# Maxima 24 steps ahead, their turn two steps later, rows of the shift sent by GpSimd, and batch 1 projected in three fp32r passes

### Which function is being tuned?

```python
def _L0_xattn_ref(x, context, w_qkv, w_proj, b_proj):
    qkv = (x @ w_qkv.T).reshape(B, N, 3, H, D).transpose(2, 0, 3, 1, 4)
    q, k, v = (qkv[0], qkv[1], qkv[2])
    kv = context.reshape(B, N_c, 2, H, D).transpose(2, 0, 3, 1, 4)
    extra_k, extra_v = (kv[0], kv[1])
    k = jnp.concatenate([extra_k, k], axis=2)
    v = jnp.concatenate([extra_v, v], axis=2)
    attn = jnp.einsum('bhnd,bhmd->bhnm', q * scale, k).astype(jnp.float32)
    attn = jax.nn.softmax(attn, axis=-1).astype(dtype)
    out = jnp.einsum('bhnm,bhmd->bhnd', attn, v)
    out = out.transpose(0, 2, 1, 3).reshape(B, N, C)
    return out @ w_proj.T + b_proj
...
def _L0_ffn_ref(x, router_w, w1, w2, bias):
    scores = jax.nn.softmax(xf @ router_w, axis=-1)
    expert_weights, top_experts = jax.lax.top_k(scores, TOP_K)
    for k in range(TOP_K):
        y = _dispatch_compute(xf, top_experts[:, k].astype(jnp.int32), w1, w2, capacity)
        out = out + y * expert_weights[:, k][:, None]
    return out.reshape(sl, bs, hs) + bias
...
x = x + jnp.tanh(g_xattn[0]) * _L0_xattn_ref(_layernorm(x, axis=-1), ctx_2048, ...)
x = x + jnp.tanh(g_ffn[0]) * _L0_ffn_ref(_layernorm(x, axis=-1), ...)
```

### What does the change do?

The lead of the maxima is 24 steps where it was 26. The turn of a group's maxima comes at step 9 of the group before, not 7. GpSimd issues the four DMAs of the shift's rows itself, after it has cut them; SyncE issued them. Batch 1 is projected from high and low parts in three fp32r passes, with units of maxima between its products; the weights are cut before the loop, by ScalarE and GpSimd. In each group the first values product moves from the third step to the fourth, behind that step's scores. Several routing steps move within their period. For the last batch GpSimd cuts the second piece of expert 1's w1 ahead of the residual. Buffers w_qkv and xnT take another place in SBUF.

```diff
-LEAD = 26
+LEAD = 24
...
-    if 2 <= c <= STEPS + 1:
+    if 2 <= c <= STEPS + 1 and s != 2:
+        if s == 3:
+            yield "values0", 0
         yield ("values0", "values1")[c % 2], (s // 2 - 1) % KT
...
-    if s == 7 and g + 1 < NGROUP:
+    if s == 9 and g + 1 < NGROUP:
         yield "turn_max", g + 1
...
-CUT_W_AT = 12
-ROUTE_AT = {9: ["attn_t0"], 10: ["attn_t1"], 11: ["proj0"], 13: ["proj1"], 14: ["stats0"], 16: ["stats1"],
-            18: ["variance", "norm"], 24: ["x1_t0"], 25: ["x1_t1"], 27: ["router"], 28: ["router_t"], 30: ["top2"],
-            32: ["expert_of"], 33: ["softmax"], 34: ["ranks"], 36: ["gates"], 40: ["scatter0", "scatter1"], 51: ["residual"]}
-LATE_ROUTE_AT = {9: ["attn_t0"], 10: ["attn_t1"], 11: ["proj0"], 13: ["proj1"], 38: ["stats0", "stats1"],
-                 39: ["variance", "norm"], 44: ["x1_t0"], 46: ["x1_t1"], 47: ["router"], 49: ["router_t"],
+ROUTE_AT = {9: ["attn_t0"], 10: ["attn_t1"], 11: ["proj0"], 13: ["proj1"], 22: ["stats0"], 25: ["stats1"],
+            26: ["variance", "norm"], 35: ["x1_t0"], 36: ["x1_t1"], 38: ["router"], 39: ["router_t"], 40: ["top2"],
+            42: ["expert_of"], 43: ["softmax"], 44: ["ranks"], 46: ["gates"], 48: ["scatter0", "scatter1"],
+            57: ["residual"]}
+LATE_ROUTE_AT = {9: ["attn_t0"], 10: ["attn_t1"], 11: ["proj0"], 13: ["proj1"], 40: ["stats0", "stats1"],
+                 41: ["variance", "norm"], 46: ["x1_t0"], 47: ["x1_t1"], 48: ["router"], 49: ["router_t"],
                  50: ["top2"], 52: ["expert_of"], 53: ["softmax"], 54: ["ranks"], 55: ["gates"], 56: ["scatter0", "scatter1"],
                  62: ["residual"]}
...
+            def shift_rows(n):
+                pool.wait_ge(shift_done, n + 1)
+                hold(7)
+                g = n % G
+                for i in range(NPART):
+                    for half in range(2):
+                        row = half * HALF + KROWS + i
+                        pool.dma_start(q6[row:row + 1, HG // 2 * g:HG // 2 * (g + 1), :].bitcast(F32)
+                                       .rearrange("o j (q t) -> o (j q) t", t=P),
+                                       neg_parts[half * 8:(half + 1) * 8, i, :].bitcast(F32)).then_inc(shift_in[g], 16)
...
             pool.wait_ge(xn_done, 1)
             cut_ctx(0)
             pool.memset(v_ones[:, :, :, D:2 * D], 1.0)
+            pool.wait_ge(w_cut, 1)
+            pool.tensor_tensor(w_qkv_lo[:, :, :], w_qkv[:, :, :], w_qkv_hi[:, :, :].bitcast(F32),
+                               ALU.subtract).then_inc(w_cut, 1)
             cut_ctx(1)
...
             cut_qk(1, 0)
             turn.step()
             cut_max()
+            shift_rows(0)
             cut_qk(1, 1)
...
-                            pool.wait_ge(pv_done, pv.at(-1 - 2 * KT))
+                            pool.wait_ge(pv_done, pv.at(-2 * KT))
...
                             pool.wait_ge(shift_in[(n - 1) % G], (i + ((n - 1) // G + 1)) * (2 * 16 * NPART))
                             cut_max()
+                            shift_rows(n)
...
                         elif what == "residual":
+                            if n == B - 1:
+                                cut_w1(1, 1)
                             hold(5)
...
-            cut_w1(1, 1)
             pool.wait_ge(res_out, B * 16)
...
                 copy_qk(0, m, bank(4 + n)).then_inc(hi_done, 1)
+                if m == 1:
+                    act.wait_ge(w_in, 16)
+                    act.activation(w_qkv_hi[:, :, :], w_qkv[:, :, :], ACT.Copy).then_inc(w_cut, 1)
...
-                copy_xnT(k, bank(6 + k)).then_inc(xnT_done, 1)
+                act.activation(xnT_hi[:, k, :], bank(6 + k), ACT.Copy).then_inc(xnT_done, 1)
...
+            def cut_xnT(k):
+                dve.wait_ge(xnT_done, 2 + k + 1)
+                dve.tensor_tensor(xnT_lo[:, k, :], bank(6 + k), xnT_hi[:, k, :].bitcast(F32), ALU.subtract) \
+                    .then_inc(xnT_cut, 1)
...
             row_max(1)
+            row_max(2)
             cut_first(3, 5, 4)
-            for u in range(2, LEAD):
+            for u in range(3, LEAD):
                 row_max(u)
-                if u == 7:
+                if u in (7, 8):
+                    cut_xnT(u - 7)
+                if u == 12:
                     link(moments(others[QT:], lambda t: x_sb[:, t, :]))
-                if u == 9:
+                if u == 14:
...
                 xn_whole, xn_low = xnT_hi[:, k, :], xnT_lo[:, k, :]
-                return [(whole, xn_whole), (whole, xn_low), (low, xn_whole)]
+                return [(whole, xn_whole), (low, xn_whole), (whole, xn_low)]
...
+            def qk_and_units(m, out):
+                for k in range(2):
+                    mm = pe.matmul(out, w_qkv[:, k, m * P:(m + 1) * P], xnT[:, k, :], start=(k == 0), stop=(k == 1))
+                    if k == 1:
+                        mm.then_inc(qkv_ready, 1)
+                    units(1)
+            def qk_parts_and_units(m, out):
+                for k in range(2):
+                    for i, (w, xn) in enumerate(parts_of(k)):
+                        if m == 0 and i == 2:
+                            pe.wait_ge(xnT_cut, k + 1)
+                        mm = pe.matmul(out, w[:, m * P:(m + 1) * P], xn, start=(k == 0 and i == 0),
+                                       stop=(k == 1 and i == 2))
+                    if k == 1:
+                        mm.then_inc(qkv_ready, 1)
+                    units(1)
+            def v_parts_and_units(j, out):
+                terms = parts_of(0) + parts_of(1)
+                for t in range(2):
+                    at = slice((2 * j + t) * P, (2 * j + t + 1) * P)
+                    for i, (w, xn) in enumerate(terms):
+                        mm = pe.matmul(out[:, t * C:(t + 1) * C], xn[:, at], w[:, 2 * C:3 * C], start=(i == 0),
+                                       stop=(i == len(terms) - 1))
+                    if t == 1:
+                        mm.then_inc(qkv_ready, 1)
+                    units(1)
+            def v_and_units(j, out):
+                for t in range(2):
+                    for k in range(2):
+                        mm = pe.matmul(out[:, t * C:(t + 1) * C], xnT[:, k, (2 * j + t) * P:(2 * j + t + 1) * P],
+                                       w_qkv[:, k, 2 * C:3 * C], start=(k == 0), stop=(k == 1))
+                    if t == 1:
+                        mm.then_inc(qkv_ready, 1)
+                    units(1)
...
             pe.wait_ge(six_act, 4)
             pe.wait_ge(six_dve, 2)
             units(2)
-            product_qk(3, bank(5)).then_inc(qkv_ready, 1)
-            units(2)
-            for j in range(2):
-                product_v(j, bank(6 + j)).then_inc(qkv_ready, 1)
-                units(2)
+            qk_and_units(3, bank(5))
+            v_and_units(0, bank(6))
+            v_and_units(1, bank(7))
             pe.wait_ge(xn_done, 2)
-            pe.wait_ge(v_out, 2)
             for k in range(2):
+                pe.wait_ge(v_out, k + 1)
                 turn_x(k, bank(6 + k)).then_inc(xnT_ready, 1)
-            units(2)
+                units(1)
             pe.wait_ge(xnT_done, 4)
+            pe.wait_ge(w_cut, 2)
             for half in range(2):
                 pe.wait_ge(lo_done[half], 2)
-            for m in range(3):
-                if m == 2:
-                    pe.wait_ge(hi_done, 4 + 1)
-                product_qk(m, bank(4 + m % 2)).then_inc(qkv_ready, 1)
-                units(2)
-            units(1)
+            qk_parts_and_units(0, bank(4))
+            qk_parts_and_units(1, bank(5))
+            pe.wait_ge(hi_done, 4 + 1)
+            qk_parts_and_units(2, bank(4))
             pe.wait_ge(hi_done, 4 + 2)
-            product_qk(3, bank(5)).then_inc(qkv_ready, 1)
-            units(2)
+            qk_parts_and_units(3, bank(5))
             turn_max(0)
-            product_v(0, bank(6)).then_inc(qkv_ready, 1)
-            units(1)
+            v_parts_and_units(0, bank(6))
+            pe.wait_ge(misc_free, 1)
+            v_parts_and_units(1, bank(7))
             pe.wait_ge(hi_done, 4 + 3)
-            for _ in range(2):
-                keep_busy(2, bank(4))
-                units(1)
-            pe.wait_ge(misc_free, 1)
-            product_v(1, bank(7)).then_inc(qkv_ready, 1)
             for _ in range(LEAD - unit.n):
                 keep_busy(2, bank(4))
                 units(1)
```

More of the change, by code:

```diff
@@ L95, in steps_at @@
         yield "ctx_v", CTX_V_AT[c]
-    if c == CUT_W_AT:
-        yield "cut_w", 0
     if c == WEIGHTS_AT:
@@ L201, in build @@
         with ExitStack() as early:
[L202 to L205, removed]
             w_qkv_lo = sb("w_qkv_lo", [P, 2, 3 * C], F32R, early)
             xnT_hi = sb("xnT_hi", [P, 2, T], F32R, early)
+            ctxk = sb("ctxk", [P, 2, T], F32, early)
         w1_raw = [sb("w1_raw0", [P, 2, F], F32)]
@@ L222, in build @@
         v_ones = sb("v_ones", [P, KT, H, 2 * D], F32, phase1)
+        with ExitStack() as early:
```

(15 more changed lines are left out.)

### What did one profiled run look like?

The page is one execution under the profiler, slowest core; times in us unless marked ns, Lnnn a source line. Parts: engine busy times, 40 slices in busy tenths (PEclk is TensorE's granted clock), DMA queues, the critical chain, the costliest instruction groups (busy, mean ns, idle before and its releaser), DMA issues.

```text
span 673.3 us, 13077 instructions
## 1 busy us (share of the span) xinstructions
PE 640.1 (95%) x4986; PEld 383.0 (57%) x4986; DVE 483.6 (72%) x723; ACT 439.0 (65%) x783; POOL 270.5 (40%) x346
## 2 busy tenths in 40 slices
PE   8989999999999999999999999998699999999993
PEld 7536333334444334444334434466599899989983
DVE  7888999997788997778998895225835644654550
ACT  1423888887677887677887787764625744764550
POOL 6062636011351740260710320275845466347533
PEclk9999999999999999999999999999989999999998
DMA  7699669753129632119854000070554535545012
GB/s 255 222 174 222 201 110 198 134 111 58 63 89 143 144 71 33 64 66 121 216 117 54 1 2 2 9 242 16 179 127 133 167 65 149 164 114 126 9 18 31
DMA packets 49280, 74.42 MB, mean 111 GB/s; under 512 B 6796, under 2 KB 32501, under 8 KB 49224
## 3 DMA queue, kind: packets, MB, share of 16 engines
q1 hardware_dynamic: 42504, 64.05, 40.0%
q0 software_dynamic: 6720, 9.61, 7.2%
HBM read 46.86 MB, written 27.36 MB: 110 GB/s over the span
## 4 chain that ended last, share of the span: by engine, by line
PE 82%; DVE 9%; ACT 4%; issue 3%; POOL 1%; POOLq 0%; DVEq 0%
PE ps L1544 20%; PE ps L1564 18%; PE ps L1738 13%; PE ps L1750 12%; DVE mx L1101 3%; PE ps L1422 2%; PE ps L1382 2%; PE ps L1450 2%; PE ps L1608 2%; ACT pexp L927 2%; PE ps L1431 1%; DVE hid_lo L1333 1%; PE ps L1574 1%; PE ps L1437 1%; PE ps L1599 1%
## 5 line engine op out<-in xcount | busy, mean ns | idle before, releaser
L1101 DVE TENSOR_REDUCE mx<-ps 128x1 f32<-128x1024 f32 x256 | 310.7, 1223 | 34.6 <-PE ps L1382 33.3
L927 ACT ACTIVATE pexp<-ps 128x512 f32<-128x512 f32 x512 | 277.8, 596 | 52.7 <-PE ps L1544 45.6
L1544 PE MATMUL ps<-q,k 50*128 50x512 f32 x512 | 186.5, 443 | 2.4 <-DVE qk L1081 1.3
L1382 PE MATMUL ps<-k,q 48*128 48x512 f32 x512 | 183.5, 444 | 3.3 <-DVE mx L1101 3.3
L1564 PE MATMUL ps<-pexp,v_ones 128*32 128x256 f32 x2048 | 163.4, 391 | 3.8 <-ACT o_t L933 3.3
L1544 PEld LDWEIGHTS ps<-q,k 50*128 50x128 f32 x512 | 76.7, 184 | 91.4 <-ACT pexp L927 53.9
L1564 PEld LDWEIGHTS ps<-pexp,v_ones 128*32 128x32 f32 x2048 | 40.8, 107 | 95.4 <-issue 72.2
L999 ACT ACTIVATE hid<-ps 128x512 f32<-128x512 f32 x64 | 38.4, 600 | 75.5 <-PE ps L1738 69.0
L1382 PEld LDWEIGHTS ps<-k,q 48*128 48x128 f32 x512 | 75.6, 184 | 12.3 <-DVE mx L1101 7.9
L1750 PE MATMUL ps<-w_hi,hid_hi 128*128 128x256 f32 x256 | 74.2, 290 | 5.3 <-DVE hid_lo L1333 5.3
L1333 DVE TENSOR_TENSOR hid_lo<-hid,hid_hi 128x512 fp32r<-128x512 f32 x64 | 51.8, 812 | 36.7 <-ACT hid_hi L1001 36.7
(11 more groups left out here) (195 smaller groups left out, 840.3 us busy)
## 6 DMA issues: line engine op xcount, KB each, us to landing
w_raw<-w SPq DMA_DIRECT2D x16, 1024.0 KB, 7.5
k<-k_parts SPq DMA_DIRECT2D x90, 128.0 KB, 5.2
q<-q_parts SPq DMA_DIRECT2D x90, 64.0 KB, 4.8
xe<-slot_rows SPq DMA_DIRECT2D x9, 518.0 KB, 4.5
slot_rows<-empty SPq DMA_DIRECT2D x16, 259.0 KB, 4.5
ctxk<-ctx_kT SPq DMA_DIRECT2D x4, 512.0 KB, 7.3
v_stash<-ctx_v SPq DMA_DIRECT2D x4, 512.0 KB, 8.4
k_parts<-ctx_hi SPq DMA_DIRECT2D x4, 512.0 KB, 3.9
```

The lines of the kernel that those rows point to most:

```text
L927: act.activation(buf[:, 2 * pair + j, :], scores_bank(st.n), ACT.Exp).then_inc(exp_done, 1)
L1101: dve.reduce_max(mx[:, u // SLOTS_PER_GROUP % 2, at:at + 1], bank(2 * (u % 2), 2).rearrange("p a t -> p (a t)"), AX_X).then_inc(max_done, 1)
L1382: mm = pe.matmul(bank(2 * (u % 2) + at), q6[rows, col, qt * P:(qt + 1) * P], k6[rows, col, at * 512:(at + 1) * 512], start=True, stop=True)
L1544: pe.matmul(scores_bank(st.n), k6[rows, col, kt * P:(kt + 1) * P], q6[rows, col, :], start=True, stop=True).then_inc(st_ready, 1)
```

### How long did it take before?

| what | value |
| --- | --- |
| time, median of 3 runs | 675.08 us (674.89 to 675.95) |
| the profiled execution's own time | 674.98 us |
| its span, mean granted TensorE clock | 673.3 us, 0.99 |
| busy over the span: PE, DVE, ACT, POOL | 640.1, 483.6, 439.0, 270.5 us |
| PE and DVE busy from 20 to 40 us | 18.66 and 18.53 of 20 us |
| PE and DVE busy from 40 to 60 us | 18.04 and 15.38 of 20 us |
| PE busy from 100 to 400 us | 293.2 of 300 us |
| a warm-up fill of two small matmuls, in the chain of waits | 0.64 us |
| a low part cut from PSUM by VectorE (128x512), in the chain | 0.70 us |

### What did the forecast say?

TensorE and VectorE were taken to share the pace before the main loop. The terms summed as 675.1 - 5 - 1 - 0.5 + 0.7 = 669.3 us, 8 times in 10 between 665 and 673.5.

### Did it help?

Slower: a run takes 4.4% more time than it did.

The changed kernel took 706.6 us (median of 4 runs, 699.93 to 715.51) against 674.99 us before (median of 4): the ratio is 1.0437, with a 95% interval of 1.0403 to 1.0472. It is slower by 4.4%, and 669.3 us had been forecast. The profiled execution was the fastest, 699.93 us with a span of 698.2 us, so the traces compared here differ by 24.9 us and the medians by 31.6 us.

A forecast was written before the change was run, and what follows sets the result against it.

The forecast's parts named there:

- The loop begins at 56.4 us, 5 us earlier: Before the main loop: TensorE loses 5.7 us of work, VectorE is done at about 56 us; 5 us gained.
- Rows of the shift that arrive late, as the way to be slower: At the loop's group boundaries: a wait of 0.8 us at 15 of them, 12 us, giving 681 us; slower had chance 0.09.
- 1 us gained from the values moved behind the next scores: In the loop: most of 12 waits for the output copy, 3.3 us, end, but one step lacks values; 1 us gained.
- 0.5 us gained from the routing in other stretches: In the loop: the weight cut leaves GpSimd's loop and routing steps move into other stretches; 0.5 us gained.
- The lead's two units come back for 0.7 us: In the loop: the two units of maxima removed from the start are done there instead; 0.7 us lost.
- The residual behind a piece of w1 is worth 0: For the last batch: the residual moved behind a piece of w1 is off the path; 0 us.

### Why was the prediction wrong?

Forecast were 669.3 us, 5.8 us faster; measured were 706.6 us, 31.6 us slower (24.9 us in the traced run). **The main cause is the lead of 24 steps together with TensorE's clock.** With the shorter lead, VectorE's last two maxima (2.5 us) stand two steps later, the normalisation chain of the third batch (6 us) follows them, and the copy of the last output's transpose, fixed at step 233, stands behind both. TensorE needs the bank that this copy frees: it idled 2.41 us at 422 us (0.43 us before), its granted clock went to half from 424.0 to 478.6 us, and the last two groups of the loop took 69.4 us where they had taken 44.5. Setting the lead alone back to 26 took the kernel to 677.9 us, and in its trace the wait and the half clock there were gone and the two groups took 44.7 us. The place of the chain was not enough by itself: put back two steps in the changed kernel it left 705.7 us, and put two steps later in the kernel before it left 674.4 us. Leaving the delay as it was and running eight warm-up matmuls (2 us) in the idle time took the kernel to 686.8 us, and the two groups to 47.2 us. So of the 24.9 us that the two groups lost, 22.3 are the clock and some 2.6 the delay. The rest of the trace nearly cancels: 8.3 us lost earlier in the loop, 8.2 us gained behind it.

Step by step:

- *The loop begins at 56.4 us, 5 us earlier.* TensorE was ready at 56.4 us. The sum was right, in part by luck: a three-pass product took 1.80 us, split in two halves by units, where 1.6 had been counted, and what that lost was made up by TensorE's waits for maxima, 3.3 us before and 0.6 us after, which had not been counted. VectorE was counted at 1.18 us a maximum and done at about 56 us; its maxima took 1.2 to 1.3 us (5.12 us for four before) and ended at 57.6 us, without a wait of TensorE for them. But the loop began at 57.7 us, since the rows of the shift landed 6.45 us after their issue, and 6.8 us at half clock followed. By the third step behind the first group all of the gain was gone (84.26 us against 84.33).
- *Rows of the shift that arrive late, as the way to be slower.* It happened, in another shape: three waits of 4.1 us together, not 15 of 0.8. Issue by GpSimd was no slower than by SyncE (2.0 to 2.4 us for four rows against 2.73). Late were the landings, 6.45 us behind the issue for the first wait and 4.5 us for the longest, with the DMA engines at or near their full share. Whether SyncE's transfers would have landed sooner is not known: the trace before has no landing time for them, and the old issuer was not run in the changed kernel. The longest wait, 1.81 us at 104 us, came behind the cut of a context at step 8, which waited for its load until 92.7 us; the turn stood at step 7 ahead of it before, and at step 9 it stands behind it in GpSimd's order.
- *1 us gained from the values moved behind the next scores.* The 3.3 us of waits went to zero, and a group with no other work took 20.87 us where it took 20.80. The gain was 0: the waits were not what set the pace there.
- *0.5 us gained from the routing in other stretches.* The stretches of the two batches with the moved routing became 2.7 and 2.8 us longer. In the third group of a batch TensorE was busy 20.9 and VectorE 20.8 of 21.4 us, and the router's products and the top-two work landed there: the group took 24.5 us. With the routing put back at its earlier steps the first of these batches took 2.0 us less, so the term should have been a loss of about 2 us a batch. In the second batch of that run rows of the shift that came late hid the effect.
- *The lead's two units come back for 0.7 us.* This is the step that failed. It priced the two units by their time and did not ask what stands behind VectorE's last maximum: a chain, and a copy whose place was fixed.
- *The residual behind a piece of w1 is worth 0.* The stretch that holds it became 8.2 us shorter, the largest gain of the change. Before, the residual (2.42 us) and the cut of w1 (4.66 us) on GpSimd ran beside three subtractions of VectorE of 0.69 us each, which took 9.66 us; TensorE idled 4.82 us and had 6.8 us at half clock. After, they do not meet, and the wait and the half clock are gone. This was read from the two traces and not run by itself. The Trainium skill, "SBUF — State Buffer", section "SBUF: two separate sides", says that VectorE with two SBUF inputs and GpSimd lock one port pair against each other for a whole instruction; the stretched subtractions of the trace agree.
- *No price was put on the clock at all.* The trace before showed the pattern, 4.82 us of idle time and a granted clock of 0.91 over the window from 460 to 500 us.

What stays open is what length of idle time takes the clock down. The traces of the change and its variants have 12 waits of 1.29 us and more from the first step of the loop on, and with 11 of them the clock went to half (a wait of 1.81 us at 104 us passed without); behind 0.45 us at 440 us it fell in one traced run and stayed in three others with the same wait. A wait of 1.40 us ahead of the loop, at 46 us, passed at full clock in the kernel before, and in the same kernel with only the normalisation later the clock went to half there for 3.4 us. And how long the half clock lasts goes with the work: with maxima in the steps it came back in 6.8 to 17 us, and in the last steps, which have none, it stayed down until the loop ended, though TensorE was busy nearly throughout. That the thinner work of the last steps holds the clock down is likely, but no run varied it; by itself it did not take the clock down in the kernel before, nor in the traced run with the lead of 26. The Trainium skill, "TensorE: Matmul & The Clock Gate", Part 1, says that "the default state is throttled, and activity releases the throttle". The trace agrees in part: the clock came back under work each time, but for 54.6 us a row of TensorE that reads fully busy did not bring it back. Not shown is whether the lead of 24 alone, in the kernel before, would have done the same; and with the lead back at 26 two of eight runs still took 691 us or more, at a mean clock of 0.962 and 0.967. Also open is the loss of the median against the profiled run of the change (6.7 us): of the other runs of the change only the lower mean clock, 0.929 to 0.941 against 0.950, is known.

### What carries over to other kernels?

Before an engine's work is moved by a few steps, look at what stands behind it on the same engine, and which fixed step of another engine waits for the end of that line; the price is that wait, not the work moved. Where TensorE is close to its limit, price each new idle time of over a microsecond with the half clock that may follow, and read the granted clock beside the busy share: here 2.4 us of idle time and the half clock behind it cost 25 us, and 2 us of useless matmuls brought the median down by 20. Small transfers that the next stage waits for should be issued with slack for the big loads that run beside them.

### What did the hardware show that was not expected?

- At half clock TensorE's row reads fully busy, 5.00 of 5 us in nine of ten windows from 425 to 475 us, with 22 to 38 matmuls in each where the kernel before had 38 to 59 from 415 to 445 us.
- The half clock was short under steps with maxima (6.8 to 17 us) and up to 54.6 us long under steps without them, with TensorE's row near fully busy in both.
- Transfers of 4 KB took 4.5 to 7.3 us to land at the late places of the traces after the change, against a median of 1.7 us.
- GpSimd and VectorE, each reading two tiles of SBUF, stretched three VectorE subtractions from 0.69 us each to 9.66 us for the three.
- Runs of one kernel spread by 22 us (675.6 to 697.5 us, eleven runs with fills in the idle times) and by 35 us (680.2 to 715.1 us, four runs with the routing also put back), where the kernel before stayed within 3.2 us (673.14 to 676.35, 17 runs); the time goes with the mean granted clock.
